# Joined loads, rows spread by TensorE, one k^T v product and a new stage order in a two-block transformer kernel

## The chip, the cores and the metric

One Trainium2 chip, all 8 of its cores. The batch of 128 sequences is divided over the cores, 16 sequences each, and no core needs anything of another. The metric is the device time of the slowest core, in microseconds (us). Engine names in the profile: PE is TensorE's matmul (PEld its weight load), DVE is VectorE, ACT is ScalarE, POOL is GpSimd, SP is SyncE. SPq and ACTq are the instructions by which these engines issue DMAs.

## The reference, cut to what matters

`x` is (128, 64, 256), `cond` is (128, 256). Two blocks follow each other:

```
ada = silu(cond) @ ada_w.T + ada_b                 # gamma1, gamma2, scale1, scale2, shift1, shift2
x1  = ln(x) * (scale1 + 1) + shift1
q, k, v = x1 @ mat_qkv_w.T + (q_bias, 0, v_bias)   # 16 heads of 16
o   = softmax(l2norm(q) * sm @ l2norm(k).T) @ v
x   = x + (o @ proj_w.T + proj_b) * gamma1
x2  = ln(x) * (scale2 + 1) + shift2
x   = x + (gelu(x2 @ fc1_w.T + fc1_b) @ fc2_w.T + fc2_b) * gamma2
# second block
q, k, v = layer_norm(x) @ (Wq, Wk, Wv) + (bq, bk, bv)
q = softmax(q, channels of a head);  k = softmax(k, tokens)
y = q @ (k^T v, per head)
h = silu(layer_norm(y) * (1 + scale) + shift) @ out_W + out_b
x = x + cond * h
```

## The kernel before, in words

A core holds its 16 sequences as 8 tiles of 128 rows (2 sequences of 64 tokens each, `TILES` = 8). Attention and the second block (the linear attention) go tile by tile, the feed-forward block goes over pairs of tiles (`T` = 2, 4 blocks). Weights stay in SBUF; the large products are made in three bf16 passes from a high and a low part of each operand (`SPLITS`).

The work is written as stages: small functions of a tile number. Each of the five engines has a list of `(stage, (place of tile 0, place of tile 1, ...))`; `in_order` sorts all stages of all layers by place and issues them in that order. So the order of every engine is written out by hand as numbers, engines run their lists strictly in order, and semaphores tie them together. A stage that waits holds back everything behind it on its engine.

Names that the prediction uses, with the lines of the kernel before where the profile shows them:

- Setup. `load_first`, `load_linear`, `store_gammas`, `load_fc2` issue the loads on SP through `load` (L309). `begin` does the same on ACT. `modulation` is L477 on PE, `carry_v_bias` L493, `gammas` L485 on PE and L593 on DVE, `embedding` L500, `carry_norm3` L512. On DVE `clear_k` (L527) zeroes `k_stack`, `modulations1` is L551 and L554, `qkv_low` L571, `split_biases` L576 to L580, `place_bias_rows` L584 to L589, `fold_gain` L628. On POOL `qvk3_low` is L447 and `fc_low` L440.
- Attention. `turn_x` L1038, `qkv` L1015 and L1024, `turn_qk` L1004, `scores` L993, `probs_v` L980, `turn_o` L968, `project` L953 and L956 on PE; `biases` L1140, `reduce_norms` L1058 and L1061, `qk_lo` L1129, `residual` L1087 on DVE. On SP `load_gain` is L770, `stack_qk` L786 and L790 (nine DMAs for two tiles), `place_v` L803 (four DMAs for two tiles, into `v_pairs`). `scores` reads what `stack_qk` moved, `probs_v` what `place_v` moved.
- Feed-forward. `turn_x` L1345, `fc1` L1365, `fc2` L1378 and L1381 on PE, `hat` L1419, `h_high` L1440, `h_low_even` L1446 on DVE, `h_low_odd` L1287 on POOL, `x2_high` L1312 and `gelus` L1324 on ACT, `load_gain` L1266 on SP.
- Second block. `qkv` L1784 and L1796, `turn_kq` L1770, `k_v_first` and `k_v_second` L1747, `q_kv` L1739, `turn_y` L1727, `project` L1713 and L1715 on PE; `y_hats` L1869, `silus` L1838, `residual` L1846 on DVE; `add` L1587 on POOL; `v_copy` L1679, `tanhs` L1644 and `load_gate` (L1631, DMA of `cond` rows into `gate`) and `store` (L1637) on ACT.

The gamma rows are computed once (16 x 512), stored to DRAM (`gammas`), and read back repeated over the 64 tokens of each sequence, one DMA for each of the two sequences of a tile.

Of the kernel before, what the change touches and what calls it, by code (L numbers as in the profile page):

```python
# [41 lines left out]
            ("L0_cond_fc1_b", F_CHUNKS), ("L1_cond_norm_g", NC_), ("L1_cond_norm_b", NC_), ("L0_cond_scale_mul", H))  # L42

# [68 lines left out]
CONSTS = 9  # L112


def condition_kernel(nc, x, cond, cond_columns, columns, qkv_w, q_bias, proj_w, ada_w, ada_b, fc1_w, fc2_w, qvk3_w, emb_w,
                     out_w, late_rows, qvk3_row, out):

    with ExitStack() as ctx:
# [32 lines left out]
class Shared:  # L151


    def __init__(self, nc, ctx):
# [13 lines left out]
        self.gammas = nc.dram_tensor("gammas", [B, 2 * C], F32, kind="Internal").ap()  # L168
# [45 lines left out]
        self.qk_bias_here = sem("qk_bias_here")  # L214
# [11 lines left out]
        self.v_bias_read = sem("v_bias_read")  # L226
# [4 lines left out]
def setup_layer(nc, ctx, setup_only, m, a, x, cond_columns, columns, qkv_w, q_bias, proj_w, ada_w, ada_b,  # L231
                fc1_w, fc2_w, qvk3_w, emb_w, out_w, late_rows, qvk3_row):
# [15 lines left out]
    b_ada_row = sb("b_ada_row", [B, 2 * C])  # L248
# [14 lines left out]
    bias_full = sb_early("bias_full", [P, 3 * C])  # L263
# [19 lines left out]
    biases_here = sem("biases_here")  # L283
# [32 lines left out]
    def sync(sp):  # L316
        def load_first(t):
# [6 lines left out]
            load(sp, bias_full[:], row(late_rows[0]), biases_here)  # L324
# [3 lines left out]
            load(sp, b_ada_row[:], row(ada_b[0:2 * C], B), ada_gamma_here)  # L328
# [4 lines left out]
        def load_linear(t):  # L333
            load(sp, qvk3_full[:], qvk3_w, qvk3_here)
            load(sp, first_rows[:], row(qvk3_row[0]), qvk3_here)
            load(sp, biases3[:], row(late_rows[1]), qvk3_here)
            load(sp, first_gain[:], columns[0:1, m.g_norm3_first:m.g_norm3_first + 1].to_broadcast([P, 1]), qvk3_here)
            load(sp, m.w_out3[:], out_w, m.w_out3_here)

        def store_gammas(t):  # L340

            sp.wait_ge(gammas_made, 1)
            sp.dma_start(m.gammas, gamma_rows[:]).then_inc(m.gammas_stored, 16)

        def load_fc2(t):
# [6 lines left out]
            (load_linear, (2,)),  # L352
            (store_gammas, (5,)),
            (load_fc2, (16,)),
        ]

    def scalar(act):
        def begin(t):
            load(act, cond_sb[:], cond_columns, cond_here)
            load_x(act, 0)  # L360
# [3 lines left out]
            act.wait_ge(ada1_here, 16)  # L364
            load(act, m.b_qk[:, 0:C], row(q_bias), m.qk_bias_here)
# [18 lines left out]
        def qvk3_high(t):  # L384
# [8 lines left out]
            (qkv_high, (4,)),  # L393
            (high(m.w_proj, proj_full[:], proj_here), (5,)),
            (high(m.w_fc1, fc1_full, fc1_here), (14,)),
            (high(m.w_fc2, fc2_full, fc2_here), (50,)),
            (qvk3_high, (66,)),
        ]

    def gpsimd(pool):  # L400
        def constants(t):
            pool.memset(m.ident[:], 0.0).then_inc(m.consts_made, 1)
            pool.wait_ge(m.consts_made, 1)
# [40 lines left out]
        def qvk3_low(c):  # L444
# [1603 lines left out]
```

## Time and profile before

| | us |
|---|---|
| median of 3 runs (lowest, highest) | 196.66 (195.97, 198.39) |
| the profiled execution | 198.01 |
| its span, slowest core (core 4) | 196.3 |
| spans of all cores | 190.5 to 196.3 |
| DMA: moved in all, packets | 17.49 MB, 24693 |

The span is from a core's first instruction to its last; 1.7 us of the profiled execution lie around it. A share of busy time is an average over stages with different limits, so the rows below are taken stage by stage.

### The profile page before, as it was taken

The page shows a single profiled execution, that of the slowest core. Times are in us where ns is not written, and L with a number is a line of the kernel's source. Part 1 is how long each engine was busy: PE and PEld are TensorE (multiplying, and loading weights), DVE is VectorE, ACT ScalarE, POOL GpSimd, SP SyncE. Part 2 cuts the span into 40 slices and gives each one's busy share as a digit, 9 for nine tenths or more (in the row PEclk, how much of TensorE's full clock was granted, in tenths as well). Part 3 has the DMA queues.
Part 4 walks back from the last instruction along what each step waited for, and adds up shares of the span by engine and source line. Part 5 has one row for each costly group of instructions (what it writes and reads, how often), then busy time and mean ns, then how long its engine had stood idle before and what let it go on. Part 6 is the DMA issues. An engine that isn't in the chain of part 4 may idle for free.

```text
span 196.3 us, 4237 instructions; the slowest of 8 cores (190.5 to 196.3 us)
## 1 busy us (share of the span) xinstructions
PE 158.6 (81%) x1437; PEld 119.9 (61%) x1448; DVE 145.2 (74%) x368; ACT 98.4 (50%) x241; POOL 103.9 (53%) x148
## 2 busy tenths in 40 slices
PE   0083859959897874999799999999999989897952
PEld 0072206735665654788689788778787866675731
DVE  2169957998889798493868978884797479878770
ACT  5052184253678490669707743875575544533210
POOL 8122843767555985542634636654373372555462
PEclk9999978786999999699999999999999999999997
DMA  5999996376653545642002004000000000030221
GB/s 39 179 320 195 298 289 231 83 179 141 162 169 67 127 106 133 128 98 57 3 0 53 3 21 117 25 3 0 3 0 0 3 0 2 2 105 5 85 75 57
DMA packets 24693, 17.49 MB, mean 89 GB/s; under 512 B 14528, under 2 KB 22336, under 8 KB 24416
## 3 DMA queue, kind: packets, MB, share of 16 engines
q1 hardware_dynamic: 21808, 14.71, 29.3%
q10 hardware_dynamic: 2864, 2.51, 5.4%
q8 instruction: 12, 0.20, 0.4%
q14 instruction: 9, 0.07, 0.1%
HBM read 11.87 MB, written 1.08 MB: 66 GB/s over the span
## 4 chain that ended last, share of the span: by engine, by line
PE 46%; DVE 13%; DMA 10%; issue 9%; SPq 8%; POOL 7%; ACT 5%; POOLq 0%; DVEq 0%; ACTq 0%
DMA s_b_ada_row<-in_ada_b 8%; PE ps_qk L1381 8%; SPq L309 5%; PE ps_s L1784 4%; PE ps_x L1747 4%; PE ps_qk L1365 4%; PE ps_qkt L1365 3%; PE ps_s L1715 3%; PE ps_qk L1015 2%; PE ps_v L956 2%; DVE f_h_split L1440 2%; SPq L786 2%; PE ps_o L1796 2%; PE ps_o L485 2%; DVE s_qvk_full L628 2%
## 5 line engine op out<-in xcount | busy, mean ns | idle before, releaser
L1381 PE MATMUL ps_qk<-w_fc,f_h_split 128*128 128x256 bf16 x192 | 22.0, 273 | 0.0
L1381 PEld LDWEIGHTS ps_qk<-w_fc,f_h_split 128*128 128x128 bf16 x192 | 18.8, 98 | 2.1
L1287 POOL TENSOR_TENSOR f_h_split<-f_h,f_h_split 128x256 bf16<-128x256 f32 x16 | 13.2, 829 | 9.6 <-DVE f_h_split L1440 9.6
L1015 PE MATMUL ps_qk<-w_qkv,a_x_split 128*128 128x512 bf16 x44 | 13.0, 435 | 5.0 <-DVE a_norms L1061 2.1
L477 PE MATMUL ps_s<-s_cond_t,s_w_ada 128*128 128x16 f32 x32 | 5.4, 316 | 10.1 <-DMA s_w_ada<-in_ada_w 10.1
L1015 PEld LDWEIGHTS ps_qk<-w_qkv,a_x_split 128*128 128x128 bf16 x48 | 4.6, 105 | 12.4 <-issue 5.6
L1365 PE MATMUL ps_qk<-f_x_split,w_fc 128*128 128x256 bf16 x96 | 11.8, 273 | 0.2 <-ACT f_h L1324 0.2
L1747 PE MATMUL ps_x<-l_v,l_k_t 64*128 64x128 f32 x64 | 11.3, 297 | 0.6 <-DVE l_kv L1877 0.5
L1365 PE MATMUL ps_qkt<-f_x_split,w_fc 128*128 128x256 bf16 x96 | 11.8, 272 | 0.0
L477 PEld LDWEIGHTS ps_s<-s_cond_t,s_w_ada 128*128 128x128 f32 x32 | 5.4, 261 | 10.0 <-issue 10.0
L832 POOL TENSOR_TENSOR a_x_t<-a_x_t,shift 128x256 f32<-128x256 f32 x8 | 4.9, 614 | 11.6 <-DVE a_x_t L1078 11.6
L1784 PE MATMUL ps_s<-w_qvk,l_x_split 128*128 128x512 bf16 x41 | 10.2, 379 | 1.0 <-DVE l_x_split L1947 0.4
L846 POOL TENSOR_TENSOR x_all<-x_all,a_branch 128x256 f32<-128x256 f32 x8 | 6.3, 786 | 8.5 <-DVE a_branch L1087 8.5
L1671 ACT ACTIVATE l_kq<-ps_o,l_k_tops 128x64 f32<-128x64 f32 x32 | 9.6, 312 | 2.1 <-DVE l_k_tops L1894 2.1
L826 POOL TENSOR_TENSOR a_qk_hat<-a_qk,a_factors 128x512 f32<-128x512 f32 x8 | 10.1, 1261 | 1.0 <-ACT a_factors L902 1.0
L1747 PEld LDWEIGHTS ps_x<-l_v,l_k_t 64*128 64x128 f32 x64 | 8.3, 186 | 3.6 <-issue 2.2
L1600 POOL TENSOR_TENSOR l_y_rstd<-l_y_var_eps,minus_half 128x1 f32<-128x1 f32 x8 | 4.6, 575 | 11.0 <-DVE l_y_var_eps L1862 10.9
L819 POOL TENSOR_TENSOR a_rstd<-a_var_eps,minus_half 128x1 f32<-128x1 f32 x8 | 4.4, 560 | 11.1 <-DVE a_var_eps L1124 11.1
L1440 DVE CAST f_h_split<-f_h 128x512 bf16<-128x512 f32 x16 | 8.5, 548 | 2.4 <-ACT f_h L1324 2.4
L440 POOL TENSOR_TENSOR w_fc<-s_fc_full,w_fc 128x512 bf16<-128x512 f32 x8 | 9.4, 1177 | 1.6 <-ACT w_fc L381 1.6
L886 ACT ACTIVATE a_v<-ps_v 128x256 f32<-128x256 f32 x8 | 3.1, 382 | 14.0 <-PE ps_v L1024 14.0
L1365 PEld LDWEIGHTS ps_qkt<-f_x_split,w_fc 128*128 128x128 bf16 x96 | 9.4, 98 | 1.1
(178 smaller groups left out, 476.2 us busy)
## 6 DMA issues: line engine op xcount, KB each, us to landing
s_fc_full<-in_fc_w SPq DMA_DIRECT2D x2, 1024.0 KB, 12.2
s_w_ada<-in_ada_w SPq DMA_DIRECT2D x3, 512.0 KB, 12.4
a_k_stack<-a_qk_t SPq DMA_DIRECT2D x24, 64.0 KB, 2.1
a_q_stack<-a_qk_t SPq DMA_DIRECT2D x12, 128.0 KB, 2.3
a_v_pairs<-a_v SPq DMA_DIRECT2D x16, 68.0 KB, 2.1
a_gain<-gammas SPq DMA_DIRECT2D x8, 128.0 KB, 3.0
f_gain<-gammas SPq DMA_DIRECT2D x8, 128.0 KB, 3.1
l_gate<-in_cond ACTq DMA_DIRECT2D x16, 64.0 KB, 2.8
```

The lines of the kernel that those rows point to most:

```text
L309: eng.dma_start(to, source, allow_slow_non_contiguous=True).then_inc(signal, 16)
L440: pool.tensor_tensor(flat(to[:, LO])[:, cols], fc_full[:, cols], flat(to[:, HI])[:, cols], ALU.subtract).then_inc(m.lows_made, 1)
L477: last = pe.matmul(ps_mod[:, (at + i) * B:(at + i + 1) * B], w_ada[:, group, c, i * P:(i + 1) * P], cond_t[:, c, :], start=(c == 0), stop= ...
L826: pool.tensor_tensor(strided(qk_hat[a][:]).rearrange("p x e g -> p x g e"), head_of(qk[a][:]), over_heads(factors[a][:]), ALU.mult).then_i ...
L1015: last = pe.matmul(ps_qk[:, :], x1_split[a][:, xs, c, :], m.w_qkv[:, ws, c, 0:2 * C], start=(i == 0 and c == 0), stop=(i == 2 and c == NC_ ...
L1287: pool.tensor_tensor(h_split[t.slot(2)][:, LO, 2 * pair + 1], h[pair % 2][:, 1], h_split[t.slot(2)][:, HI, 2 * pair + 1], ALU.subtract).th ...
L1365: last = pe.matmul(ps_h[pair % 2][:, i], m.w_fc1[:, ws, c, f * P:(f + 1) * P], x2_split[a][:, xs, c], start=(k == 0 and c == 0), stop=(k = ...
L1381: last = pe.matmul(ps_y[:, i], h_split[a][:, hs, f, i * P:(i + 1) * P], m.w_fc2[:, ws, f], start=False, stop=(f == F_CHUNKS - 1 and k == 2))
L1440: dve.tensor_copy(h_split[t.slot(2)][:, HI, 2 * pair:2 * pair + 2], h[pair % 2][:]).then_inc(h_hi_made, 1)
L1671: act.activation(kq[t.slot(3)][:, i * L:(i + 1) * L], ps_k[:, c, s * L:(s + 1) * L], ACT.Exp, bias=k_tops[a][:, c, s:s + 1], scale=-1.0, a ...
L1747: last = pe.matmul(ps_kv[:, c, s], k_t[t.slot(2)][own, chans], v[t.slot(3)][own, chans], start=True, stop=True)
L1784: last = pe.matmul(ps_qv, x3_split[a][:, xs, c], m.w_qvk3[:, ws, c, 0:2 * C], start=(i == 0 and c == 0), stop=(i == 2 and c == NC_ - 1))
```

## The change

Six edits. (1) Bias rows that were loaded by DMA, repeated over all partitions, come as one row of 2304 values on one partition; TensorE multiplies a column of ones with them and so spreads them into PSUM. (2) The gamma and gate loads of the two sequences of a tile are one DMA each; `gammas` is laid out by sequence parity in DRAM and stored by two DMAs. (3) In the second block `v` is written by ScalarE in two halves into a zeroed buffer of twice the width, and `k_v` is two products over 128 rows and 256 columns in place of four over 64 rows and 128 columns; GpSimd zeroes the three buffers. (4) GELU's high parts (`h_high`) are copied by ScalarE, not VectorE. (5) `w_qvk3`'s first row is read from `qvk3_w` itself. (6) The places of nearly all stages in all five lists are new.

```diff
-        self.gammas = nc.dram_tensor("gammas", [B, 2 * C], F32, kind="Internal").ap()
+        self.gammas = nc.dram_tensor("gammas", [SEQ, 2, TILES * C], F32, kind="Internal").ap()
 # load_first, load_linear, begin
-            load(sp, bias_full[:], row(late_rows[0]), biases_here)
-            load(sp, b_ada_row[:], row(ada_b[0:2 * C], B), ada_gamma_here)
-            load(sp, biases3[:], row(late_rows[1]), qvk3_here)
-            load(act, m.b_qk[:, 0:C], row(q_bias), m.qk_bias_here)
+            load(act, rows_sb[:], rows, rows_here)
 # store_gammas
-            sp.dma_start(m.gammas, gamma_rows[:]).then_inc(m.gammas_stored, 16)
+            for i in range(2):
+                sp.dma_start(m.gammas[:, i].rearrange("s (n c) -> n s c", c=C), gamma_rows[:, i * C:(i + 1) * C]
+                             ).then_inc(m.gammas_stored, 16)
 # setup, tensor
+        def spread(to, columns, stop=True):
+            return pe.matmul(to, ones_row[:, 0:to.shape[0]], rows_sb[:, columns], start=True, stop=stop)
+            spread(ps_gamma[0:B, :], ADA_B, stop=False)      # in gammas
+            spread(ps_biases[:, C:2 * C], OUT_B)             # in biases, which was carry_v_bias
+            spread(ps_fc2_b, FC2_B)
+            spread(ps_biases[:, 0:C], PROJ_B, stop=False)
 # joined loads
+def over_tokens(rows):
+    return rows[:, None].to_broadcast([SEQ, L, rows.shape[1]])
 # attention, load_gain
-            for s in range(SEQ):
-                source = gamma1[s:s + 1, t.n - 1:t.n + 1, 0:C]
-                sp.dma_start(gain[s * L:(s + 1) * L, t.n % 4 - 1:t.n % 4 + 1, :], source.to_broadcast([L, 2, C])
-                             ).then_inc(gain_here[(t.n // 2) % 2], 16)
+            sp.dma_start(gain[:, t.n % 4 - 1:t.n % 4 + 1].rearrange("p t c -> p (t c)"),
+                         over_tokens(m.gammas[:, 0, (t.n - 1) * C:(t.n + 1) * C])).then_inc(gain_here[(t.n // 2) % 2], 16)
 # feed-forward, load_gain
-                sp.dma_start(gain[a][s * L:(s + 1) * L], source.to_broadcast([L, T, C])).then_inc(gain_here[a], 16)
+            sp.dma_start(flat(gain[a][:]), over_tokens(m.gammas[:, 1, t.n * T * C:(t.n + 1) * T * C])).then_inc(gain_here[a], 16)
 # second block, load_gate
-            for s in range(SEQ):
-                act.dma_start(gate[t.slot(4)][s * L:(s + 1) * L], gates[s:s + 1, t.n, :].to_broadcast([L, C])
-                              ).then_inc(gate_here[t.slot(4)], 16)
+            act.dma_start(gate[t.slot(4)][:], over_tokens(gates[:, t.n])).then_inc(gate_here[t.slot(4)], 16)
 # feed-forward, scalar (was dve.tensor_copy in vector)
+                act.activation(h_split[t.slot(2)][:, HI, 2 * pair:2 * pair + 2], h[pair % 2][:], ACT.Copy).then_inc(h_hi_made, 1)
 # second block
-            act.activation(v[t.slot(3)][:], ps_qv[:, C:2 * C], ACT.Copy).then_inc(v_made, 1)
+            for s in range(SEQ):
+                own = slice(s * L, (s + 1) * L)
+                last = act.activation(v[t.slot(3)][own, :, s], ps_qv[own, C:2 * C].rearrange(by_chunk, c=NC_), ACT.Copy)
-                last = pe.matmul(ps_kv[:, c, s], k_t[t.slot(2)][own, chans], v[t.slot(3)][own, chans], start=True, stop=True)
+                last = pe.matmul(ps_kv[:, c].rearrange("p s l -> p (s l)"), k_t[t.slot(2)][:, c * P:(c + 1) * P],
+                                 v[t.slot(3)][:, c].rearrange("p s l -> p (s l)"), start=True, stop=True)
+            pool.memset(v[t.n][:], 0.0).then_inc(v_zeroed, 1)       # zero_v, three times
 # places: those that the prediction speaks of
 # SP
-            (load_first, (0,)), (load_linear, (2,)), (store_gammas, (5,)), (load_fc2, (16,)),
+            (load_first, (0,)), (load_linear, (6,)), (store_gammas, (3,)), (load_fc2, (10,)),
-            (load_gain, (1, 8, 9, 10, 11, 23, 25, 29)),
-            (place_v, (3, 6, 7, 15, 17, 21, 22, 28)),
-            (stack_qk, (4, 13, 14, 19, 20, 24, 26, 27)),
+            (load_gain, (2, 4, 11, 17, 20, 27, 29, 30)),
+            (place_v, (1, 7, 13, 14, 16, 21, 24, 26)),
+            (stack_qk, (5, 8, 12, 15, 18, 19, 22, 23)),
-            (load_gain, (12, 18, 30, 31)),
+            (load_gain, (9, 25, 28, 31)),
 # setup, DVE
-            (clear_k, (9.5,)), (modulations1, (10,)), (place_bias_rows, (37,)), (fold_gain(1), (64,)),
+            (clear_k, (0,)), (modulations1, (10,)), (place_bias_rows, (36,)), (fold_gain(1), (67,)),
 # setup, ACT
-            (qkv_high, (4,)),
+            (qkv_high, (2,)),
 # setup, POOL
-            (fc_low(m.w_fc2, FC2_HIGH, 1), (40,)), (qvk3_low(0), (47,)), (qvk3_low(1), (48,)),
+            (fc_low(m.w_fc2, FC2_HIGH, 1), (45,)), (qvk3_low(0), (44,)), (qvk3_low(1), (49,)),
 # second block, ACT
-            (load_gate, (95, 96, 97, 98, 146, 149, 157, 163)),
+            (load_gate, (126, 142, 151, 160, 165, 177, 178, 182)),
-            (tanhs, (134, 135, 148, 154, 161, 162, 166, 168)), (store, (147, 152, 158, 164, 165, 167, 169, 170)),
+            (tanhs, (148, 154, 161, 168, 174, 176, 179, 183)), (store, (170, 172, 175, 180, 181, 184, 185, 186)),
 # second block, PE (tiles 6 and 7)
-            k_v_first 133, 142; k_v_second 135, 143; project 3: 141
+            k_v 129, 134; project 3: 135
```

## Rows read from the trace of the kernel before

**Rows 1.** The page, parts 1 and 2: busy engines; GB/s in 40 slices.

```profile
PE 158.6 (81%) x1437; PEld 119.9 (61%) x1448; DVE 145.2 (74%) x368; ACT 98.4 (50%) x241; POOL 103.9 (53%) x148
...
GB/s 39 179 320 195 298 289 231 83 179 141 162 169 67 127 106 133 128 98 57 3 0 53 3 21 117 25 3 0 3 0 0 3 0 2 2 105 5 85 75 57
```

**Rows 2.** Span and granted clock of single cores.

```profile
core 3: 194.4 us, clock 0.951
core 4: 196.3 us, clock 0.960
```

**Rows 3.** Stretches of core 4: busy time, clock, DMA share, GB/s.

```profile
60.00:80.00 20.00, 13.85 (x206) 11.01 (x205) 17.43 (x34) 10.80 (x21) 14.67 (x14) 0.96 0.53 114
...
100.00:120.00 20.00, 19.69 (x198) 16.43 (x198) 16.45 (x44) 9.81 (x25) 10.61 (x14) 1.00 0.11 30
```

**Rows 4.** Waits of PE: us in total, times, longest.

```profile
PE ps_s L477 <- DMA s_w_ada<-in_ada_w: 10.1, 1, 10.1
PE ps_x L1038 <- DVE a_x_t L1078: 4.1, 2, 3.9
PE ps_qkt L1345 <- DVE a_qk_t L1129: 2.5, 1, 2.5
```

**Rows 5.** Timeline of the head: start, duration, instruction, count.

```profile
13.45 3.47 DVE L527 MEMSET a_k_stack<- 128x4096 uint32 x1 [0.80 <-issue]
...
18.50 1.91 PE L493 MATMUL ps_qkt<-s_proj_full,s_b_v_wide 128*128 128x256 f32 x4
...
26.76 3.34 PE L485 MATMUL ps_o<-s_w_ada,s_cond_t 128*16 128x512 f32 x4 [2.34 <-DMA s_b_ada_row<-in_ada_b]
```

**Rows 6.** The chain that ended last, in order of time: start, duration.

```profile
170.63 0.64 PE ps_x L1747 x4
...
172.08 0.87 PE ps_s L1715 x4
```

**Rows 7.** Groups by line: the casts on DVE.

```profile
L1440 DVE CAST f_h_split<-f_h 128x512 bf16<-128x512 f32 x16 | 8.5, 548 | 2.4 <-ACT f_h L1324 2.4
```

**Rows 8.** Timeline, ACT: copies of two sizes.

```profile
97.44 0.63 ACT L1312 ACTIVATE f_x_split<-f_x 128x512 bf16<-128x512 f32 x1 [1.08 <-POOL f_x L1282]
...
161.28 0.38 ACT L1679 ACTIVATE l_v<-ps_s 128x256 f32<-128x256 f32 x1 [0.79 <-PE ps_s L1784]
```

**Rows 9.** Timeline, DVE, PE and POOL between 61 and 77 us.

```profile
61.03 1.42 DVE L628 SCALAR_TENSOR_TENSOR s_qvk_full<-s_qvk_full,s_minus_g_norm,s_first_rows 128x256 f32<-128x256 f32 x1
...
63.64 1.24 PE L1015 MATMUL ps_qk<-w_qkv,a_x_split 128*128 128x512 bf16 x5 [1.44 <-DVE a_norms L1061]
...
72.81 3.29 POOL L447 TENSOR_TENSOR w_qvk<-s_qvk_full,w_qvk 128x768 bf16<-128x768 f32 x2
...
72.88 3.37 DVE L1419 TENSOR_SCALAR f_x_hat<-x_all,f_mean_var,f_rstd 128x256 f32<-128x256 f32 x2 [0.20 <-POOL f_rstd L1277]
...
85.55 0.74 DVE L1419 TENSOR_SCALAR f_x_hat<-x_all,f_mean_var,f_rstd 128x256 f32<-128x256 f32 x2 [0.20 <-POOL f_rstd L1277]
```

**Rows 10.** DMA issues of SP.

```profile
69.00 1.24 SPq L770 DMA_DIRECT2D a_gain<-gammas  x2
...
84.37 2.60 SPq L803 DMA_DIRECT2D a_v_pairs<-a_v  x4
```

**Rows 11.** The page, parts 3 and 6: queue of ACT, issues to landing.

```profile
q10 hardware_dynamic: 2864, 2.51, 5.4%
...
f_gain<-gammas SPq DMA_DIRECT2D x8, 128.0 KB, 3.1
l_gate<-in_cond ACTq DMA_DIRECT2D x16, 64.0 KB, 2.8
```

**Rows 12.** Timeline, PE: a later product with `v_pairs` (tile 6).

```profile
91.25 1.13 PE L980 MATMUL ps_o<-a_v_pairs,a_e 128*64 128x34 f32 x32
```

**Rows 13.** Timeline of the tail: ACTq, DVE.

```profile
183.95 1.12 ACTq L1631 DMA_DIRECT2D l_gate<-in_cond  x2
...
192.54 0.42 DVE L1846 TENSOR_TENSOR l_branch<-ps_s,l_gate 128x256 f32<-128x256 f32 x1 [1.24 <-PE ps_s L1715]
```

More of the change, by code:

```diff
@@ L42 @@
             ("L0_cond_fc1_b", F_CHUNKS), ("L1_cond_norm_g", NC_), ("L1_cond_norm_b", NC_), ("L0_cond_scale_mul", H))
+_ROWS = tuple(itertools.accumulate((0, C, C, C, C, 2 * C, 3 * C)))
+Q_BIAS, PROJ_B, OUT_B, FC2_B, ADA_B, QVK3_B = (slice(a, b) for a, b in zip(_ROWS, _ROWS[1:]))
 class Tile:
@@ L111, with condition_kernel @@
 PROJ_PARTS, FC1_PARTS, FC2_PARTS = 1, 1 + FC_PARTS, 1 + 2 * FC_PARTS
-CONSTS = 9
-def condition_kernel(nc, x, cond, cond_columns, columns, qkv_w, q_bias, proj_w, ada_w, ada_b, fc1_w, fc2_w, qvk3_w, emb_w,
-                     out_w, late_rows, qvk3_row, out):
+CONSTS = 10
+def condition_kernel(nc, x, cond, cond_columns, columns, rows, qkv_w, proj_w, ada_w, fc1_w, fc2_w, qvk3_w, emb_w, out_w, out):
     with ExitStack() as ctx:
@@ L122, in condition_kernel @@
         with ExitStack() as setup_only:
-            s = setup_layer(nc, ctx, setup_only, m, a, x, cond_columns, columns, qkv_w, q_bias, proj_w, ada_w, ada_b,
-                            fc1_w, fc2_w, qvk3_w, emb_w, out_w, late_rows, qvk3_row)
+            s = setup_layer(nc, ctx, setup_only, m, a, x, cond_columns, columns, rows, qkv_w, proj_w, ada_w, fc1_w, fc2_w,
+                            qvk3_w, emb_w, out_w)
         f = feed_forward_layer(nc, ctx, m, a)
@@ L515, in tensor @@
         return [
+            (q_bias, (0,)),
             (modulation(0, 0, ada1_here), (1,)),
-            (carry_v_bias, (4,)),
-            (gammas, (6,)),
+            (biases, (3,)),
+            (gammas, (7,)),
             (modulation(2 * NC_, 2, ada2_here), (10,)),
-            (embedding, (12,)),
+            (embedding, (14,)),
             (carry_norm3, (18,)),
@@ L1741, in q_kv, with k_v @@
             last.then_inc(y_done, 1)
-        def k_v(t, s, signal):
-            own = slice(s * L, (s + 1) * L)
-            for c in range(NC_):
-                chans = slice(c * P, (c + 1) * P)
-                last = pe.matmul(ps_kv[:, c, s], k_t[t.slot(2)][own, chans], v[t.slot(3)][own, chans], start=True, stop=True)
-            last.then_inc(signal, 1)
-        def k_v_first(t):
+        def k_v(t):
             pe.wait_ge(k_t_made, t.n + 1)
@@ L1755, in k_v_first @@
             after(pe, attention.o_lo_made, TILES * (t.n == 0))
-            k_v(t, 0, kv_first)
-        def k_v_second(t):
-            pe.wait_ge(kv_first, t.n + 1)
-            k_v(t, 1, kv_done)
+            for c in range(NC_):
+                last = pe.matmul(ps_kv[:, c].rearrange("p s l -> p (s l)"), k_t[t.slot(2)][:, c * P:(c + 1) * P],
+                                 v[t.slot(3)][:, c].rearrange("p s l -> p (s l)"), start=True, stop=True)
+            last.then_inc(kv_done, 1)
         def turn_kq(t):
```

384 lines of the change are left out of this document (194 added, 190 removed).

## The prediction

> **What bounds the kernel now.** I read the busy time of each engine first, then the stretches, the waits of PE, the chain that ended last, and the timelines of the places that the new lists touch. PE is busy 158.6 of 196.3 us [rows 1]. Between 100 and 120 us it is busy 19.7 of 20, and 13.9 of 20 between 60 and 80 [rows 3]. So the kernel has a head in which PE waits for loads (10.1 us for the first weights, untouched by the change), a middle in which other engines and SP's queue hold PE up, a long stretch where PE's own work is the bound, and a tail that is one long chain through all engines. A microsecond of PE work saved in the long stretch is worth nearly one; ScalarE's and GpSimd's time is worth something only where it lies in a chain. The cores end between 190.5 and 196.3 us; core 4 is the slowest, then core 3 with 194.4 [rows 2], and the slowest counts.
>
> The sums are made against the profiled execution, span 196.3, time 198.0. The median of the runs, 196.66, is 1.35 below that, and I carry a difference of span over to it. A difference under 2%, 3.9 us, can hardly be told from none.
>
> **One k^T v product.** Before, a tile has four products of 64 x 128 with 128 columns, shown as two groups of four records at 0.64 us a group: 1.28 us. The new ones are two products over 128 rows with 256 columns. The same shape in float32 stands in the chain as the second block's output product, four records in 0.87 us [rows 6]. That saves 0.41 us a tile, 3.3 us over eight, all where PE is the bound or in the last chain: **-3.3** (bounds -3.3 and 0, if PE waits instead). The zeroing of the wider buffers is three memsets on GpSimd ahead of need, nothing. `v_copy` becomes two copies; one of 256 columns takes 0.38 us [rows 8], so at most 3.0 us more on ScalarE in all. VectorE's `q_maxima` waits for it, 0.3 us later.
>
> **The head.** `clear_k`, 3.5 us on VectorE, stood ahead of the first modulation, and PE waited 3.9 us for what follows [rows 4, 5]. It now comes first in VectorE's list, while the columns are still on their way, so this wait should go. What fills it: ScalarE now copies w_qkv's high part ahead of the first x_hat (estimate from 0.38 us for 256 columns and 0.63 for 512 [rows 8]: 1.8 us for both halves), and three spreads are added ahead of the first `qkv`. `carry_v_bias` took 1.91 us for four records of 256 columns [rows 5], two records to a product, so a spread is 0.96 us at that speed and three are 2.9. The first `qkv` therefore starts about when it did. The q_bias spread hides in the 10.1 us wait. Next, `gammas`: the 2.3 us wait for b_ada_row goes [rows 5]. Its own spread of 512 columns adds two records, 1.7 us at the 0.83 us a record seen here and 0.9 at the pace of the output product [rows 5, 6]. If PE has not idled before, the four records take 1.7 us instead of 3.3. For core 4 this is -2.3 + 0.9 - 1.6 = -3.0; but core 3 ends only 1.9 earlier, and then sets the time: **-2.0** (bounds -3.3 and +0.5, the spreads with nothing given back). About 0.9 MB less is loaded; the queue drains earlier, but the linear block's weights are now issued behind the round trip of the gammas. They were wanted at about 46 us; I price this at nothing by itself, because an emptier queue returns the gammas sooner. `split_biases` and the sum of b_ada change place and operand, not length; the VectorE time of `place_bias_rows` stays.
>
> **The middle.** `fold_gain(1)` ended just ahead of `reduce_norms`, and PE then sat idle 1.44 us for the norms; it now comes several places later, behind two `qk_lo`. Both `x_hat` of the feed-forward block's first pair took 3.37 us beside GpSimd's two `qvk3_low` (3.29 us), where the next pair takes 0.74 [rows 9]; PE waited 2.5 us for the `qk_lo` behind them [rows 4]. In the new list only one half of `qvk3_low` (1.6 us), then one `fc_low`, lies there. And a gain load that first waits for a residual no longer stands ahead of `stack_qk(5)`; it issued for 1.24 us [rows 10]. Against that, `place_v(5)` now sits between the stacks of 5 and 7. I take **-2.0**, a third of the 6.1 us that PE idles between 60 and 80 (bounds -4 and +1). The Trainium skill, SBUF — State Buffer, "SBUF: two separate sides", calls this pair of ports an exclusive lock held for a whole instruction; by it the second GpSimd operation could block `x_hat` again, and of this term 1 us would be left. The trace agrees with the lock so far: 3.37 beside 3.29.
>
> **GELU's high parts on ScalarE.** VectorE loses 16 casts, 8.5 us [rows 7]; ScalarE gains 16 copies of 0.63 [rows 8], 10 us. ScalarE is busy 98.4 of 196 us, VectorE 145.2. PE is the bound there, so VectorE's relief is worth little, and behind a high part now queue the next GELUs, x3's high parts and the exponentials: **+0.5** (0 to +3). The gate loads are 8 issues instead of 16, which gives ScalarE back 0.5 us each, hidden.
>
> **The tail.** `k_v(7)` now comes ahead of `project(3)` on PE, where the old second half came after it. That is up to 0.9 us on the last chain [rows 6]: **-0.5** (-0.9 to 0).
>
> **The joined loads.** As two loads they take 3.1 us from issue (128 KB) and 2.8 (64 KB) [rows 11]. The nearest row for the joined one is the 128 KB load: no cost. But the source of a joined load is written with the count of two sequences outermost, where each old one had 64. If the load can only be divided by that outer count, two of the 16 engines carry all of it. The trace has no such load. Price: the best slice moves 320 GB/s [rows 1], 20 per engine, 50 ns a KB; ScalarE's queue has 5.4% of 16 x 196.3 us for 2.51 MB [rows 11], 67 ns a KB. A gate load has 64 KB for each of two engines: 3.2 to 4.3 us; a gain load of two tiles 6.4 to 8.6. Most have tens of us of slack, two places don't. First, the feed-forward's `load_gain(1)` now stands directly ahead of `place_v(7)`: issued at 84.4, landed about 87 + 2.1 before [rows 10], wanted at 91.25 [rows 12], it would land at 94 to 96. Second, the gate loads 5, 6 and 7 now follow the sixth tanh; before, the last ones went out at 183.95, and the last residual took its gate at 192.54 [rows 13]. Three in a row, 3.2 us each, land at 189.8, 193 and 196.2, 3.6 us late. At 4.3 us each the last lands at 183.95 + 2.6 + 12.9 = 199.5, 6.9 late. Between no cost and 13.8 us (4.9 at `place_v(7)`, 6.9 in the tail, and 2.0 for weights of the second block behind `load_gain(1)`) I take **+5.4** (2.4 and 3.0), since both places have the division by two as their only unknown, and I hold that likelier than not.
>
> The page DMA: Bandwidth & Descriptors of the Trainium skill ("Why a DMA increments its semaphore by 16 and not by 1") says that a DMA runs on the largest number of engines, at most 16, that divides the slowest dimension of both access patterns, and its "Rules for kernel authors" warn of a leading repeat of c copies. By that it is two engines; without it the sum would be 189.4. No run shown here tells.
>
> **Sum.** -3.3 - 2.0 - 2.0 + 0.5 - 0.5 + 5.4 = -1.9. Span 194.4, profiled time 196.1, median 196.66 - 1.9 = **194.8**.
>
> **Rivals.**
> 1. The joined loads cost nothing. For it: the 128 KB row, 3.1 us. Against: the outer count of two. -7.3, 189.4 us. 27%.
> 2. The joined loads cost their upper price and more is waited for: loads on two engines hold up what is queued behind them, at `place_v(7)`, at the last three gates and at `carry_norm3`, 13.8 us. -7.3 + 13.8 = +6.5, 203 us. It is slower than before by 2% once they cost over 11.2 us. For it: both orders in the lists are tight. Against: packets at 67 ns are a mean that holds idle gaps. 13%.
> 3. The change doesn't do what it says: the product is shorter, but k^T v waits for the two copies of v and for ScalarE's fuller list. Joined loads free, -3.3 is lost and 2 us of waits come: -7.3 + 3.3 + 2 = -2.0, 194.7 us. The 98.4 us of ScalarE speak against it. 10%.
>
> **How the numbers follow.** The forecast's case has 50% and spans 190.5 to 199 by its bounds. The range of 188 to 200.5 takes in most of rival 1, all of 3 and the near end of 2. Faster by over 2% (under 192.7): most of rival 1 and a fifth of the forecast's case, 0.38. Slower by over 2% (over 200.6): 0.13. Within: 0.49.
>
> **What would show it.** Right: four `k_v` records of 128 rows in about 0.87 us; no wait for b_ada_row, PE busy between 14 and 18; gate loads 5.5 to 7 us from issue to landing, gain loads 9 or more, a wait of PE's `probs_v` (6) for v_pairs, VectorE's last residuals waiting for l_gate. Wrong: landings near 3 us (then rival 1), PE's stretch 100 to 180 with waits for h_split behind ScalarE (then rival 3), or a wait of `carry_norm3` for its weights of several us.

## The result and the profile after

The changed kernel takes **221.91 us** (median of 4 runs, 221.23 to 222.69), where the kernel before, run beside it, took 197.52: a ratio of **1.123, 95% interval 1.113 to 1.133**. The forecast was 194.8 us, 1.9 below the median shown before; the time went up by 24 us. Medians here take in every execution, while ratios and their intervals leave out those in which part of the chip ran slower.

The page of the changed kernel's slowest core, parts 1, 2 (granted clock, DMA share) and 4 (the chain that ended last):

```profile
PE 169.0 (77%) x1426; PEld 126.4 (58%) x1426; DVE 131.8 (60%) x354; ACT 110.0 (50%) x265; POOL 104.5 (48%) x152
...
PEclk9999999559999955985699857999999999999965
DMA  5998039368162554310001100010000000011111
...
PE 34%; DMA 26%; SPq 13%; DVE 12%; issue 7%; ACT 5%; POOL 2%; POOLq 0%; DVEq 0%; ACTq 0%
DMA a_gain<-gammas 12%; PE ps_qk L1410 10%; SPq L801 5%; DMA a_v_pairs<-a_v 5%; DMA l_gate<-in_cond 4%; DMA s_proj_full<-in_proj_w 4%; PE ps_s L1804 4%; SPq L818 3%; SPq L805 3%; PE ps_qk L1394 2%; PE ps_qkt L1394 2%; PE ps_o L1816 2%; PE ps_v L971 2%; PE ps_x L1779 2%; PE ps_v L1768 1%
```

VectorE has lost 13.4 us of work and ScalarE gained 11.6, on different cores [rows 1]; the high parts are 8.5 of the first and 10 of the second. A quarter of the chain is now DMA, and its largest part is a load that the forecast had only half looked at: `a_gain`, the attention layer's gammas.

The waits of VectorE and of PE there (us in total, times, longest):

```profile
DVE a_branch L1102 <- DMA a_gain<-gammas: 19.0, 2, 10.9
...
DVE l_branch L1865 <- DMA l_gate<-in_cond: 8.6, 3, 3.6
```

```profile
PE ps_s L1804 <- DVE l_x_split L1966: 9.1, 1, 9.1
PE ps_o L524 <- DMA s_first_gain<-in_columns: 7.4, 1, 7.4
PE ps_s L1741 <- issue: 4.6, 2, 3.5
PE ps_s L468 <- DMA s_rows<-in_rows: 3.9, 1, 3.9
PE ps_qkt L1374 <- DVE f_x_hat L1448: 3.8, 1, 3.8
```

Against [rows 4, 5] the 4.1 us for `a_x_t` and the 2.3 for `b_ada_row` have gone, and waits that end in a joined load have come. PE's 9.1 us names VectorE, but VectorE was itself held: it is the shadow of the second `a_gain` wait. The issues of SP's queue (L785 `a_gain`, L1284 `f_gain`, L818 `v_pairs`), then the same loads in the chain:

```profile
86.52 0.55 SPq L1284 DMA_DIRECT2D f_gain<-gammas  x1
87.19 3.37 SPq L818 DMA_DIRECT2D a_v_pairs<-a_v  x4
90.66 0.53 SPq L785 DMA_DIRECT2D a_gain<-gammas  x1
113.52 0.53 SPq L1284 DMA_DIRECT2D f_gain<-gammas  x1
114.14 0.51 SPq L785 DMA_DIRECT2D a_gain<-gammas  x1
```

```profile
51.55 10.06 DMA a_v_pairs<-a_v
...
90.66 11.36 DMA a_gain<-gammas
...
112.75 0.70 DVE f_branch L1478
114.14 14.04 DMA a_gain<-gammas
129.43 2.74 PE ps_s L1804 x6
132.17 1.28 PE ps_o L1816 x12
...
141.09 1.29 PE ps_s L1804 x6
142.38 0.67 PE ps_o L1816 x12
```

Before, the counterpart of the load at 90.66 went out at 69.00 [rows 10], and that of the one at 114.14 at 87.07. Now the first stands behind `place_v(7)`, and the second behind the feed-forward's `load_gain(2)`, which waits for that layer's first residual (112.75). The residuals of the attention layer that read them (VectorE), before and after:

```profile
91.36 0.42 DVE L1087 TENSOR_TENSOR a_branch<-ps_v,a_gain 128x256 f32<-128x256 f32 x1 [2.17 <-PE ps_v L956]
106.30 0.43 DVE L1087 TENSOR_TENSOR a_branch<-ps_v,a_gain 128x256 f32<-128x256 f32 x1
```

```profile
102.15 0.42 DVE L1102 TENSOR_TENSOR a_branch<-ps_v,a_gain 128x256 f32<-128x256 f32 x1 [8.18 <-DMA a_gain<-gammas]
128.29 0.42 DVE L1102 TENSOR_TENSOR a_branch<-ps_v,a_gain 128x256 f32<-128x256 f32 x1 [10.86 <-DMA a_gain<-gammas]
```

So each load had 22 and 19 us to its reader before; now VectorE wants it 3.3 us after its issue both times (93.97 and 117.43). They land 11.4 and 14.0 us after their issues. In the second wait every engine stops, as its stretches show (busy time of PE, PEld, DVE, ACT, POOL; granted clock, DMA share, GB/s):

```profile
120.00:122.00 2.00, 0.32 (x3) 0.04 (x1) 0.00 (x0) 0.55 (x1) 1.13 (x2) 1.00 0.13 43
122.00:125.00 3.00, 0.00 (x0) 0.00 (x0) 0.00 (x0) 0.00 (x0) 0.00 (x0) 0.94 0.13 51
125.00:128.00 3.00, 0.00 (x0) 0.00 (x0) 0.00 (x0) 0.00 (x0) 0.00 (x0) 0.50 0.12 48
128.00:131.00 3.00, 1.57 (x4) 0.59 (x5) 2.71 (x8) 1.18 (x3) 0.00 (x0) 0.50 0.00 0
```

This is the row that decides the case. The only loads in flight then are `f_gain` and `a_gain`, 256 KB each, and the DMA share is 0.13: two of 16 engines are 0.125. Two loads are in flight, and it is still two engines, so both use the same ones. They move about 50 GB/s together, where the best slice before had 320 [rows 1]. PE sat idle, its granted clock fell to 0.50 (1.2 GHz), and its first groups afterwards took 2.74 and 1.28 us where the same ones take 1.29 and 0.67 at full clock (chain above).

### The profile page after: what moved, and what is told of

Read it like the earlier page. It is cut to its first block, busy times and chain, and to the rows that moved or that the text cites. A ratio compares the mean times of both kernels' runs of the same rounds, so it can differ in the third digit from the quotient of the medians.

```text
span 219.5 us, 4204 instructions; the slowest of 8 cores (208.8 to 219.5 us)
## 1 busy us (share of the span) xinstructions
PE 169.0 (77%) x1426; PEld 126.4 (58%) x1426; DVE 131.8 (60%) x354; ACT 110.0 (50%) x265; POOL 104.5 (48%) x152
## 4 chain that ended last, share of the span: by engine, by line
PE 34%; DMA 26%; SPq 13%; DVE 12%; issue 7%; ACT 5%; POOL 2%; POOLq 0%; DVEq 0%; ACTq 0%
DMA a_gain<-gammas 12%; PE ps_qk L1410 10%; SPq L801 5%; DMA a_v_pairs<-a_v 5%; DMA l_gate<-in_cond 4%; DMA s_proj_full<-in_proj_w 4%; PE ps_s L1804 4%; SPq L818 3%; SPq L805 3%; PE ps_qk L1394 2%; PE ps_qkt L1394 2%; PE ps_o L1816 2%; PE ps_v L971 2%; PE ps_x L1779 2%; PE ps_v L1768 1%
## 5 line engine op out<-in xcount | busy, mean ns | idle before, releaser
L933 ACT ACTIVATE a_e<-ps_s,minus_shift 128x1024 f32<-128x1024 f32 x8 | 8.9, 1112 | 10.2 <-PE ps_s L1008 10.2
L1804 PEld LDWEIGHTS ps_s<-w_qvk,l_x_split 128*128 128x128 bf16 x48 | 4.6, 103 | 15.4 <-DVE l_x_split L1966 10.5
L995 PE MATMUL ps_o<-a_v_pairs,a_e 128*64 128x34 f32 x256 | 10.5, 242 | 2.7 <-issue 2.7
L895 ACT ACTIVATE a_squares<-a_qk 128x512 f32<-128x512 f32 x8 | 5.0, 630 | 14.6 <-DVE a_qk L1155 14.6
L995 PEld LDWEIGHTS ps_o<-a_v_pairs,a_e 128*64 128x64 f32 x256 | 9.6, 157 | 4.2 <-issue 4.1
L1342 ACT ACTIVATE f_h<-ps_qkt,columns 128x256 f32<-128x256 f32 x16 | 6.7, 474 | 10.3 <-DVE f_h_split L1468 9.2
L1468 DVE TENSOR_TENSOR f_h_split<-f_h,f_h_split 128x256 bf16<-128x256 f32 x16 | 7.9, 501 | 6.0 <-ACT f_h_split L1349 5.8
L524 PE MATMUL ps_o<-s_qvk_full,s_b_norm_wide 128*128 128x512 f32 (+1 forms) x8 | 5.5, 864 | 7.4 <-DMA s_first_gain<-in_columns 7.4
L1394 PEld LDWEIGHTS ps_qk<-f_x_split,w_fc 128*128 128x128 bf16 x96 | 9.6, 104 | 1.9 <-issue 0.4
L1743 PE MATMUL ps_s<-w_out,l_tanh 128*128 128x256 f32 x32 | 10.0, 443 | 0.0
```

What stands on the lines that cost most here:

```text
L933: act.activation(flat(e[a][:]), flat(ps_s[:]), ACT.Exp, bias=m.minus_shift[:]).then_inc(exp_made, 1)
L995: last = pe.matmul(o_blocks[s * L:(s + 1) * L, 2 * i:2 * i + 2].rearrange("p r e -> p (r e)"), e[a][:, s, i], v_pairs[:, t.slot(4), s, :, ...
L1342: act.activation(h[pair % 2][:, i], ps_h[pair % 2][:, i], ACT.Gelu, bias=m.b_fc1[:, f:f + 1]).then_inc(h_made, 1)
L1394: last = pe.matmul(ps_h[pair % 2][:, i], m.w_fc1[:, ws, c, f * P:(f + 1) * P], x2_split[a][:, xs, c], start=(k == 0 and c == 0), stop=(k = ...
L1468: dve.tensor_tensor(h_split[t.slot(2)][:, LO, 2 * pair], h[pair % 2][:, 0], h_split[t.slot(2)][:, HI, 2 * pair], ALU.subtract).then_inc(h_ ...
L1743: last = pe.matmul(ps_out, tanh[a][:, c], m.w_out3[:, c], start=False, stop=(c == NC_ - 1))
```

## The experiments

Ratios are to the kernel before, in runs on the same chip; its median lay between 197.5 and 198.4 us. A difference between two experiments in us is that of their medians, and their ratios stand beside it; where the two differ (the high parts above all) the ratio decides.

**All joined loads split again.** The new functions, head and order stay.

```diff
-    act.dma_start(gate[t.slot(4)][:], over_tokens(gates[:, t.n])).then_inc(gate_here[t.slot(4)], 16)
+    for s in range(SEQ):
+        act.dma_start(gate[t.slot(4)][s * L:(s + 1) * L], gates[s:s + 1, t.n, :].to_broadcast([L, C])
+                      ).then_inc(gate_here[t.slot(4)], 16)
```

The same for both gain loads.

> The changed kernel with the gamma and gate loads split again, one DMA per sequence as before; layout of gammas, order and all else stay. Theory 1 (a joined load moves over two engines, 7 us or more of data for 256 KB): 3 us to landing again, the waits for a_gain (11.4 and 14 us in the chain of the changed kernel) and l_gate (9.5) go, 192 to 200 us. Theory 2 (the new order is to blame, which puts the sixth and eighth gain load behind late waits; the length of a load is secondary): those loads still go out at 90.7 and 114.1 us, so most stays, 208 to 216 us. Theory 3 (ScalarE's fuller list holds PE up): no change, 220 to 223 us.

Measured: **190.64 us, ratio 0.961 (0.953 to 0.969)**. That is a little below the 192 of theory 1. The joined loads cost 31.3 us, and the rest of the change is a gain of 3.9%. Run a second time as a base for later kernels:

> The change with each joined load written as two again, once more, as the base of the three kernels that run beside it. It measured 190.6 us, ratio 0.961. All theories: the same within 0.5%.

190.85 us, ratio 0.965 (0.958 to 0.972). Part 6 of the page of the first of the two runs (KB each, us from issue to landing):

```profile
a_gain<-gammas SPq DMA_DIRECT2D x8, 128.0 KB, 3.4
...
f_gain<-gammas SPq DMA_DIRECT2D x8, 128.0 KB, 3.3
l_gate<-in_cond ACTq DMA_DIRECT2D x16, 64.0 KB, 2.6
```

**Where the loads stand.** The joined loads stay; `load_gain(5)` and `load_gain(7)` of the attention layer leave their places behind `place_v(7)` and the feed-forward's `load_gain(2)`.

```diff
-            (load_gain, (2, 4, 11, 17, 20, 27, 29, 30)),
+            (load_gain, (2, 4, 11, 17, 20, 21.5, 29, 27.5)),
```

> The changed kernel, loads still joined, but on SP the gain load of tiles 4 and 5 goes ahead of the stack of tiles 6 and 7, and that of tiles 6 and 7 ahead of the third gain load of the feed-forward. Theory 1: the two long waits for a_gain shrink, but each joined load still takes 8 us or more and holds up v_pairs and the stacks behind it, and the gates stay: 203 to 212 us. Theory 2: 192 to 199 us. Theory 3: no change.

208.41 us, ratio 1.052 (1.041 to 1.062): 13.5 us less than the changed kernel, 18 more than with split loads. This is theory 1. VectorE's 19 us for `a_gain` are gone, but PE waits 7.7 us for `q_stack` (3.0 in the changed kernel) and still 6.2 for `first_gain` (7.4): loads on two engines hold up what follows them.

The same move with split loads:

> The split loads, and besides load_gain(5) and load_gain(7) of the attention layer taken out from behind place_v(7) and the feed-forward's load_gain(2) on SP's queue. VectorE still waited 4.8 us for a_gain in the split kernel. Theory A (what is left of that wait is a transfer that goes out late and is on the path): 2 to 4 us less than the split kernel, 187 to 189 us. Theory B (with short transfers the wait is filled by other engines' work and the earlier loads push v_pairs and q_stack back by as much): no difference, within 1 us of 190.6.

191.26 us, ratio 0.963 (0.955 to 0.971), the same as the split kernel (0.965). Theory B holds: with short transfers their place is worth nothing.

**The joined loads alone, in the old order.**

```diff
+            sp.dma_start(gain[:, t.n % 4 - 1:t.n % 4 + 1].rearrange("p t c -> p (t c)"),
+                         over_tokens(m.gammas[:, 0, (t.n - 1) * C:(t.n + 1) * C])).then_inc(gain_here[(t.n // 2) % 2], 16)
```

In the kernel before, with the new layout of the gammas in DRAM, and `f_gain` and the gates joined likewise.

> The kernel before with only the joined loads (and the layout of gammas that they need); its own order, in which gain loads go out early. Theory 1: gate loads land 3 us and more late in the tail, the gain loads hold up what is queued behind: 199 to 206 us. Theory 2: as before or a little faster, 195 to 198 us.

213.47 us, ratio 1.074 (1.062 to 1.086), above the 199 to 206 of theory 1, so its count of who waits was too short as well. There it isn't the gains that are waited for, but small loads behind them on SP's queue:

```profile
PE ps_s L992 <- DMA a_q_stack<-a_qk_t: 15.9, 3, 12.4
```

**The same joined load over more engines.** The gammas are stored eight times in DRAM, so that one joined load names 16 source rows of 8 tokens each, and not 2 of 64. Same bytes into SBUF, same places in the order; the gates stay joined over two.

```diff
-        self.gammas = nc.dram_tensor("gammas", [SEQ, 2, TILES * C], F32, kind="Internal").ap()
+        self.gammas = nc.dram_tensor("gammas", [SEQ * REPEATS, 2, TILES * C], F32, kind="Internal").ap()
...
+    return rows[:, None].to_broadcast([SEQ * REPEATS, L // REPEATS, rows.shape[1]])
```

> The changed kernel with the gammas stored eight times over in DRAM, so that a joined gain load reads sixteen rows, each eight times, in place of two rows 64 times: one issue, the same 256 KB, the same 2 KB runs, only the outermost count is 16 and not 2. Gate loads stay joined over two. Theory 1 (the outermost count divides the load): gain loads land in 3 to 4 us, the gates still in 6 or more, 197 to 205 us. If a joined load is slow for its size or its repeats: no change, 220 to 223 us.

193.95 us, ratio 0.977 (0.970 to 0.984). That is below the 197 to 205 of theory 1: 28.0 of the 31.3 us come back with the gain loads alone. That a gain load is one DMA is harmless; the outermost count of its source is not. With two copies, a count of four:

> The change with the gammas stored twice in DRAM, so that a joined gain load has an outermost count of four; the gates stay joined over two. With eight copies (a count of sixteen) it took 194.0 us, with one (a count of two) 221.9. Theory A (as many engines as the outermost count): loads of 256 KB on four engines, DMA share near 0.25 where they run alone, half as long as on two; the time lies between, nearer to the fast end, since half of each wait and its cover go: 200 to 208 us. Theory B (the number of engines does not follow the count; what helped was another layout of the store): 194 or 222 us, and no share of 0.25.

205.46 us, ratio 1.042 (1.033 to 1.051). Counts of 2, 4 and 16 give 221.9, 205.5 and 194.0 us. The stretch in which its `f_gain` and `a_gain` run together (columns as above):

```profile
110.00:112.00 2.00, 0.30 (x3) 0.02 (x1) 0.00 (x0) 0.53 (x1) 1.13 (x2) 1.00 0.26 88
112.00:114.00 2.00, 0.00 (x0) 0.00 (x0) 0.00 (x0) 0.00 (x0) 0.00 (x0) 0.82 0.20 76
```

0.26 is four of 16 engines, at nearly twice the rate; the second stretch holds the end of the loads. Both expectations of theory A came in.

**The gates' part.** Only the gate loads are split, by the first diff.

> The change with only the gate loads written as two again; the gain loads stay joined. Theory A (the gain loads carry nearly all of the 31 us, since two of them follow each other on SP's queue; in the changed kernel the gates held VectorE for 8.6 us, part of it in the shadow of the chain): 3 to 6 us less than the changed kernel, 216 to 219 us. Theory B (both kinds weigh by their waits, 19.0 and 8.6 us): 8 to 10 us less, 212 to 214 us.

216.92 us, ratio 1.099 (1.090 to 1.108): the gates are 5.0 of the 31 us, theory A, which leaves 26 for the gains by subtraction; spread over 16 engines, the gains gave back 28.0, so the two parts are known to some 2 us.

**The other terms, undone in the new order.** All with split loads. First k^T v as four products:

```diff
-                last = pe.matmul(ps_kv[:, c].rearrange("p s l -> p (s l)"), k_t[t.slot(2)][:, c * P:(c + 1) * P],
-                                 v[t.slot(3)][:, c].rearrange("p s l -> p (s l)"), start=True, stop=True)
+                last = pe.matmul(ps_kv[:, c, s], k_t[t.slot(2)][own, c * P:(c + 1) * P], v[t.slot(3)][own, c, s],
+                                 start=True, stop=True)
```

> The split loads, but k^T v again as four products of 64 rows by 128 columns in two stages with a semaphore between them, the second stage one place behind the first in PE's list; the wider v stays. Theory A (the prediction's term): eight tiles at 0.41 us more on PE, 3.3 us more than the split kernel, 193.9 us. Theory B (most of the saved time is given back as PE waits, the other end of the bounds): within 1 us of 190.6.

198.84 us, ratio 1.009 (1.005 to 1.013), 8.0 us more than the split kernel: over twice theory A. The groups, four and four products against two of twice the width, and then VectorE's wait for them in this kernel:

```profile
154.54 0.71 PE L1783 MATMUL ps_x<-l_v,l_k_t 64*128 64x128 f32 x4
...
155.77 0.71 PE L1783 MATMUL ps_x<-l_v,l_k_t 64*128 64x128 f32 x4
```

```profile
DVE l_kv L1914 <- PE ps_x L1783: 12.1, 8, 4.0
```

With the one product VectorE waits 2.0 us, in the kernel before 0.9. VectorE's `mask` (L1914) needs the whole product, and when its second half comes later, all that is queued behind `mask` waits too. The second half's place was chosen here (one stage behind the first), so 8.0 us is what this placing costs, not a bare price of the product.

Then GELU's high parts back on VectorE, each ahead of its low part:

```diff
-                act.activation(h_split[t.slot(2)][:, HI, 2 * pair:2 * pair + 2], h[pair % 2][:], ACT.Copy).then_inc(h_hi_made, 1)
+                dve.tensor_copy(h_split[t.slot(2)][:, HI, 2 * pair:2 * pair + 2], h[pair % 2][:]).then_inc(h_hi_made, 1)
...
-            (h_high(0), (76, 89, 108, 130)),
+            (h_high(0), (88.5, 116.5, 151.5, 180.5)),
```

> The split loads, but GELU's high parts are cast by VectorE again, each just ahead of its own low part in VectorE's list; ScalarE loses the 16 copies. Theory A (the prediction's term, +0.5 for the change): the casts are 8.5 us of VectorE's time in stretches where PE is the bound, so 0.5 us less than the split kernel to 1 us more. Theory B (VectorE is what the new lists are tight on, since it waits for gains and holds PE's operands): 2 to 5 us more, 193 to 196 us.

197.54 us, ratio 0.991 (0.985 to 0.998): 2.7% above the split kernel's 0.965, about 5 us. Theory B, for these places of the casts in VectorE's list; others were not tried.

**The same two pieces alone, in the old order.** The one product in the kernel before (the diff of the change, with `k_v` at the places of `k_v_first`):

> The kernel before with the one k^T v product alone (the wider v, the two copies of it, its clearing), at the places of the old first half; all else as before. Theory A (the prediction's term): 3.3 us less, 193.4 to 194.2 us. Theory B (as the undoing in the split kernel, 8.0 us with its fence and the waits behind it): 6 to 8 us less. Theory C (in the old order other engines set the pace): within 1 us of the kernel before.

197.83 us, ratio 0.997 (0.992 to 1.002). Theory C: it is worth nothing there, though the groups are shorter, 8.4 us of PE for 32 records where before 64 took 11.3:

```profile
L1762 PE MATMUL ps_x<-l_v,l_k_t 128*128 128x256 f32 x32 | 8.4, 386 | 0.8 <-DVE l_kv L1879 0.8
```

The high parts on ScalarE in the kernel before:

```diff
+            (h_high(0), (75.3, 85.3, 104.3, 122.3)),
+            (h_high(1), (75.6, 85.6, 104.6, 122.6)),
```

> The kernel before with GELU's high parts copied by ScalarE alone, two behind every second GELU; all else as before. Theory A (the prediction's term): 0.5 us more (0 to 3). Theory B (VectorE held PE's operands, as the 6.7 us of undoing it in the split kernel say): 4 to 7 us less. Theory C (the gain needs the new order around it): 2 us less to 3 us more, while undoing it in the new order cost 6.7.

201.47 us, ratio 1.014 (1.006 to 1.022). Theory C, inside its range at +2.8. VectorE now waits for ScalarE's copies, 14.8 us in 7 waits:

```profile
DVE f_h_split L1450 <- ACT f_h_split L1331: 14.8, 7, 4.4
```

Both together in the old order:

> The kernel before with both pieces, the one k^T v product and GELU's high parts on ScalarE, and its old order, head and loads. Alone the first was worth nothing and the second cost 2.8 us. Theory A (the old order can't use them): 1 to 4 us slower than the kernel before. Theory B (each frees what the other needs): 2 to 5 us faster.

201.46 us, ratio 1.019 (1.013 to 1.024). Theory A. And both undone in the new order:

> The split loads with both pieces undone: four k^T v products in two stages and GELU's high parts on VectorE. What is left of the change is the head and the new order. Theory A (new order and lighter pieces belong together; the costs of undoing them, 8 and 5 us, add up): 12 to 14 us more than the split kernel, 203 to 205 us, slower than the kernel before. Theory B (they overlap, since the same waits take up both): 8 to 10 us more, 199 to 201 us. Theory C (the head and the order are worth by themselves what the prediction gave them, 2.0 and 2.5 us): 192 to 194 us.

208.40 us, ratio 1.057 (1.051 to 1.062), above all three expectations. The new order and head without the pieces are 5.7% slower than the kernel before, the pieces without the order 1.9% slower, and together they are 3.5 to 3.9% faster. Each figure holds for the places at which the pieces were put here.

Two milestones of PE show where. The second layer's matmuls of the feed-forward (`fc2`) in the split kernel, in the one with both undone, and the output products of the split kernel (nanoseconds min/median/max, first and last start):

```profile
L1415 PE MATMUL ps_qk<-w_fc,f_h_split x192: 271/273/417, 94.2 to 153.9; 128*128 128x256 bf16 x192
...
L1750 PE MATMUL ps_s<-w_out,l_tanh x32: 379/379/382, 164.0 to 185.3; 128*128 128x256 f32 x32
```

```profile
L1404 PE MATMUL ps_qk<-w_fc,f_h_split x192: 270/273/421, 93.7 to 165.9; 128*128 128x256 bf16 x192
```

The medians over the eight cores of one profiled execution each, in us (the split kernel was profiled twice):

| kernel | first `fc2` | last `fc2` | last output product | first to last `fc2` | last `fc2` to the end product |
|---|---|---|---|---|---|
| before | 91.8 | 152.3 | 188.4 | 60.6 | 35.6 |
| changed | 104.8 | 174.9 | 210.1 | 70.2 | 35.2 |
| split loads, first run | 90.3 | 151.7 | 183.1 | 60.7 | 31.4 |
| split loads, second run | 90.5 | 150.3 | 181.8 | 59.5 | 31.4 |
| split, four products | 89.9 | 153.3 | 189.3 | 62.8 | 36.0 |
| split, highs on VectorE | 92.2 | 157.7 | 189.0 | 65.2 | 31.4 |
| split, both undone | 91.8 | 163.5 | 199.4 | 71.7 | 36.0 |
| before, one product | 92.1 | 152.2 | 188.9 | 60.1 | 36.4 |
| before, highs on ScalarE | 92.7 | 155.3 | 190.7 | 63.0 | 35.3 |
| before, both | 92.0 | 154.4 | 189.7 | 62.4 | 35.8 |

The last column is the steadiest: 4.2 us less with split loads in both runs. Before the first `fc2` they gain 1.3 to 1.5 us. The stretch from first to last `fc2` spans 60.5 to 60.7 over the cores before, but 59.4 to 61.9 in the first run with split loads, so between -0.1 and 1.1 us of gain can't be told from none. The end gets shorter only in the new order with the one product (and short loads: the changed kernel has 35.2); the stretch grows by 4.4 to 5.7 when VectorE has the casts too.

## Why the prediction was wrong, point by point

**The failed step: the joined loads**, +5.4 where 31.3 was measured (221.9 against 190.6). The mechanism was named, and the rows confirm it: two engines, share 0.13. By the rule that the prediction cited from the Trainium skill, DMA: Bandwidth & Descriptors, "Why a DMA increments its semaphore by 16 and not by 1", a DMA gets the largest number of engines up to 16 that divides the slowest dimension of both patterns; the shares 0.13 and 0.26 at counts of 2 and 4 agree. The price of one load was not too low either: 256 KB at 50 GB/s are 5.2 us (an estimate from the stretches above), under the 6.4 to 8.6 taken. What failed was the list of who waits, and with it the price: at most 13.8 for two places, where the waits stood at others too.

- `load_gain(5)` and `load_gain(7)` were not followed. The text says that most loads have tens of us of slack and two places don't. These two had 22 and 19 us before, and 3.3 in the new lists. It checked the feed-forward's `load_gain(1)` and the gates, and said of the moved gain load only that `stack_qk(5)` gets free of it. But that load now goes out at 90.66 and not at 69, and its follower waits behind another layer's residual. They held VectorE for 19.0 us, and moving them alone gave 13.5 us back. Of the 17.8 us that this left, some 5 are the gates; the rest is spread over loads held up behind others; no run takes it apart.
- `place_v(7)`, 2.4 us taken: PE stood idle 2.7 us ahead of `probs_v(6)` in the changed kernel (line below), 1.0 to 3.6 on the eight cores, and not at all there on the slowest core with split loads. The trace names no releaser ("issue"), but it is the wait and the size that were forecast. Its copies also delay the gain load behind them.

```profile
97.15 1.80 PE L995 MATMUL ps_o<-a_v_pairs,a_e 128*64 128x34 f32 x32 [2.73 <-issue]
```

- The gates: 3.0 us taken for the tail, though the working in the text gives 3.6 to 6.9; there were three waits of together 8.6 us, where [rows 13] had none, worth 5.0 by the run with the gates split. So this part was inside its bounds.
- `carry_norm3` (`s_first_gain`), 2.0 only in the upper bound: PE waited 7.4 us there on the slowest core, 1.5 and 2.1 in the two runs with split loads.
- Loads queue behind each other on the same two engines: 51.55 us, `v_pairs` lands after 10.06 us, with an `f_gain` issued 1.2 us ahead of it. The same page of the Trainium skill says in that section that hardware-issued DMAs take the lowest-numbered engines; the share of 0.13 with two of them in flight agrees. The bounds were made place by place, each load by itself, so 13.8 was no upper bound: even in the old order, where nothing was moved, the joined loads cost 7.4%, over 14 us.
- PE's clock was not in the sum: mean 0.885 on the slowest core, against 0.949 with split loads and 0.960 before [rows 2]. The same products kept PE busy for 166.7 us in the changed kernel and 158.5 with split loads, medians of the eight cores. So about 8 of the 31 us may be the clock and the rest waiting, an estimate that takes no account of work in the shadow of a wait.

**One k^T v product**, -3.3. The record count and 0.86 us a group in the chain are as said [rows 6], and over all tiles PE's time for them fell from 11.3 to 8.3 us. Its worth isn't a number of its own: 0 in the old order, 8.0 in the new one as it was undone here.

**The head**, -2.0. The number is near, the path isn't. The first `qkv` was to start about when it did, and it starts at 17.7 us with split loads (18.0 in the first run) and at 19.7 before, medians of the cores. Some 1.3 us of this are there at the first modulation already, which starts at 7.0 us and started at 8.3: the first weights, called untouched by the change, land earlier, and no run shows why. The wait for `a_x_t` went and the spreads took its place, as said. The rest was read from core 4 alone. Of the eight cores before, only two waited for `b_ada_row` (2.3 and 1.3 us), and on the other seven the four records of `gammas` took 1.89 us, as they do now, and not 3.34. So they had little to give back: they start at 22.2 us with split loads and started at 22.9. In the changed kernel the three spreads take 2.8 us from the first start to the next stage, 2.9 said, and `gammas` 1.0 and 1.9, 0.9 and 1.7 said:

```profile
12.77 1.19 PE L468 MATMUL ps_qkt<-s_rows,s_ones_row 1*128 1x256 f32 x2 [0.58 <-DMA s_proj_full<-in_proj_w]
...
15.60 2.07 PE L504 MATMUL ps_qkt<-s_proj_full,s_b_v_wide 128*128 128x256 f32 x4
...
20.62 1.03 PE L468 MATMUL ps_o<-s_rows,s_ones_row 1*16 1x512 f32 x2
21.58 1.89 PE L493 MATMUL ps_o<-s_w_ada,s_cond_t 128*16 128x512 f32 x4
```

**The middle**, -2.0. Not there: the first `fc2` starts 1.3 to 1.5 us earlier, less than the first `qkv` did. Both first `x_hat` took 0.73 us with split loads, not 3.37, so this wait did shrink. They now come first, at 66.61; GpSimd's first half of `qvk3_low`, from 67.02, took 1.83 us, and its second half, later and with no `x_hat` beside it, 1.64. The lock that the prediction cited from the Trainium skill (SBUF — State Buffer, "SBUF: two separate sides") goes to the one that starts first, and the 1.83 agrees; the case that the prediction feared, GpSimd first, did not occur for this pair. In place of the old wait PE waits 1.2 to 2.2 us for `x_hat` itself. And the 6.1 us of idle time of which the term was a third were core 4's, the most of all cores: between 60 and 80 us PE was busy 15.1 us in the median of the cores before (13.9 to 15.7), and 15.1 with split loads too (13.7 to 16.9).

**GELU's high parts**, +0.5. Wrong in sign: 2.7% for the change in the new order, 1.4% against it in the old one. "VectorE's relief is worth little since PE is the bound" read a busy share, though VectorE's casts stand between GELU and `fc2`, and that stretch is what grows when VectorE has them.

**The tail**, -0.5. The end after the last `fc2` is 31.4 us with split loads and 35.6 before, and with four products it is back at 36.0. So the end gained from the product; no run tries the place of `k_v(7)` by itself.

Without the joined loads the terms sum to -7.3, and -7.8 and -6.7 were measured. That agreement is an accident: of the five terms one had the wrong sign, the middle gave nothing, the head came by another path, the product's worth hangs on the order, and the tail's was not tried. Of the rivals, the first (free loads, 189.4) has the split kernel's time by the same accident; the second had the right mechanism and a price of 13.8 that was less than half of the real one.

What stays open: how the 31 us divide between clock and waits more closely than the estimate above, since no run separates them; and what the pieces are worth at other places in the lists, the second half of the four products above all.

## What to carry to other kernels

Before you merge two broadcast loads into one, look at the outermost count of the source as the instruction carries it: here a count of two put 256 KB on two engines, and two cures worked, a DMA for each source row (190.6 us) and sixteen source rows for one DMA (194.0, with the gates left joined). When a transfer gets slower and the order changes at once, follow every instance of it to its issue and to its reader, those that had slack before above all, and sum the queue on the engines that it shares. Price a piece together with the order that is meant for it: two pieces that were worth nothing or less in the old order, and an order that cost 5.7% without them (at the places tried), together gained 4%. And read a wait on all cores before pricing it: two terms of the forecast came from the one core that idled most.

## What the runs showed of the hardware

- DMAs whose source has an outermost count of 2 or 4 ran at a DMA share of 0.13 or 0.26, with about 50 and 88 GB/s, so 22 to 25 GB/s an engine; with a count of 16 the 256 KB landed after 3.7 (`f_gain`) and 4.9 us (`a_gain`) in the median.
- Two such DMAs in flight shared the same two engines: no more rate, share 0.13.
- While PE sat idle in the second wait for a gain, its granted clock fell to 0.50, and it was still there from 128 to 131 us; the first groups after took 2.1 and 1.9 times as long as the same ones at full clock.
